# Batch loops of the two attention stages written out in straight line

### Which function is being tuned?

```python
x = x + 0.5 * ffn(layernorm(x))    # softmax attention with sinks, then 32 experts, top 4
x = x + attn(layernorm(x))         # window attention + linear attention, then an MLP
x = x + 0.5 * ffn(layernorm(x))    # the first block's weights again
# in ffn, for each sequence of 512 tokens:
h = rmsnorm(x) ; q, k, v = h @ qkv_w + qkv_b ; q, k = rope(q), rope(k)    # 16 heads of 64, 4 kv heads
logits = q @ k.T / 8, masked to a window of 128 ; attn = exp(logits - logaddexp(lse, sink))
x = x + (attn @ v) @ proj_w + proj_b
# in attn: heads of width 8
attn_out = softmax over a window of 128 ; ssm_out = elu-feature linear attention with a running sum
```

### What does the change do?

The nine loops over b in these two functions (four engines in the softmax stage, all five in the other) become Python loops, which the compiler sees as three copies of the body with b = 0, 1, 2. Every wait's value, and every address that was worked out from b, is then a constant. Conditions that told a register from a number now tell b from 0. The order of the instructions and what each waits for stay. The loops of the MLP and of the expert stages are not touched.

```diff
@@ sink_attention: DVE @@
                 rows_norm(0)
                 rope(0, None)
-                with dve.Fori(0, NB - 1) as b:
+                for b in range(NB - 1):
                     pairs(b, False)
                     rope(b + 1, b)
                 pairs(NB - 1, True)
@@ POOL @@
-                with pool.Fori(0, NB - 1) as b:
+                for b in range(NB - 1):
                     scale_heads(b)
                     rotate(b + 1)
@@ ACT @@
-                with act.Fori(0, NB - 1) as b:
+                for b in range(NB - 1):
                     pairs(b, False)
                     round_chunks(b + 1, b)
@@ PE @@
                 def turn_rows(b):
                     pe.wait_ge(normed, b + 1)
-                    if not isinstance(b, int):
+                    if b:
                         pe.wait_ge(hT_ready, b)
...
-                with pe.Fori(0, NB - 1) as b:
+                for b in range(NB - 1):
                     pairs(b, False)
                     products(b + 1, b)
@@ window_and_linear: DVE @@
-                    if not isinstance(b, int):
+                    if b:
                         dve.wait_ge(u_made, b * RES)
...
-                    if blk or not isinstance(b, int):
+                    if blk or b:
                         dve.wait_ge(featured, b * BPS + blk)
...
-                with dve.Fori(0, NB - 1) as b:
+                for b in range(NB - 1):
                     pairs(b, False)
                     products(b + 1, b)
@@ SP @@
-                with sp.Fori(0, NB - 1) as b:
+                for b in range(NB - 1):
                     place(b + 1)
@@ POOL @@
-                        if isinstance(b, int) and q >= 2:
+                        if b == 0 and q >= 2:
                             pool.wait_ge(summed, (q - 1) * SUMS)
...
-                        if isinstance(b, int):
+                        if b == 0:
 
                             return
...
-                with pool.Fori(0, NB - 1) as b:
+                for b in range(NB - 1):
                     fetch(b + 1)
                     outers(b + 1, True)
                     residual_rows(b + 1)
```

### Where does the old version spend its time?

The page is one execution under the profiler, slowest core; times in us unless marked ns, Lnnn a source line. Parts: engine busy times, 40 slices in busy tenths (PEclk is TensorE's granted clock), DMA queues, the critical chain, the costliest instruction groups (busy, mean ns, idle before and its releaser), DMA issues. The chain is left out here.

```text
span 1769.1 us, 35409 instructions
## 1 busy us (share of the span) xinstructions
PE 1246.4 (70%) x10929; PEld 865.8 (49%) x10964; DVE 1176.1 (66%) x3034; ACT 820.6 (46%) x1985; POOL 697.1 (39%) x746
## 2 busy tenths in 40 slices
PE   3798989983588616777777855798989983578600
PEld 1465656663266404546464633465656562366400
DVE  4777777766655438878887854787777766655322
ACT  1465656552444315556564631565656562444200
POOL 1614141410277458273734001614141410377475
PEclk9899999995599958989898977898989996699855
DMA  4400000000043701010000000000000000143722
GB/s 110 171 2 2 2 1 2 1 2 24 18 99 99 70 24 30 8 26 10 24 12 12 2 0 1 1 2 2 1 1 2 1 2 24 28 98 100 63 52 65
DMA packets 59889, 52.93 MB, mean 30 GB/s; under 512 B 13426, under 2 KB 51956, under 8 KB 59764
## 3 DMA queue, kind: packets, MB, share of 16 engines
q0 software_dynamic: 10240, 20.99, 7.6%
q1 hardware_dynamic: 47588, 29.16, 5.6%
q10 hardware_dynamic: 1936, 1.07, 0.2%
HBM read 33.36 MB, written 15.73 MB: 28 GB/s over the span
## 5 line engine op out<-in xcount | busy, mean ns | idle before, releaser
L639 ACT ACTIVATE f_probs<-bank,f_neg_max 128x256 f32<-128x256 f32 (+1 forms) x512 | 200.0, 446 | 87.5 <-DVE f_neg_max L493 84.3
L584 POOL TENSOR_TENSOR f_y<-f_raw,f_scale 128x1024 f32<-128x1024 f32 x32 | 60.8, 1901 | 425.2 <-DVE f_scale L529 425.2
L1117 POOL DMA_INDIRECT f_tile_rows<-rows,f_tile_tokens x192 | 183.6, 956 | 51.6 <-issue 50.2
L493 DVE TENSOR_REDUCE f_neg_max<-bank 128x2 f32<-128x512 f32 (+1 forms) x256 | 156.9, 617 | 58.5 <-PE bank L762 58.5
L500 DVE TENSOR_TENSOR f_p_low<-bank,f_p_high 128x512 f16<-128x512 f32 (+1 forms) x256 | 157.7, 616 | 45.1 <-ACT f_p_high L654 45.0
L778 PE MATMUL bank<-const,f_probs 128*128 128x128 f32 x896 | 154.1, 292 | 18.7 <-ACT f_probs L639 18.0
L654 ACT ACTIVATE f_p_high<-bank 128x512 f16<-128x512 f32 (+1 forms) x256 | 140.3, 548 | 29.0 <-PE bank L778 26.5
L1201 DVE COPY f_tile_actT<-bank 128x128 f32<-128x128 f32 x192 | 55.9, 291 | 138.2 <-PE bank L1165 137.1
L797 PE MATMUL bank<-f_v_low,f_p_high 128*128 128x65 f16 x896 | 112.3, 198 | 40.7 <-DVE f_p_low L500 37.7
L1160 PE MATMUL bank<-w_up,f_tile_rowsT 128*128 x384 | 134.0, 432 | 0.0
L797 PEld LDWEIGHTS bank<-f_v_low,f_p_high 128*128 128x128 f16 x896 | 81.6, 97 | 99.0 <-DVE f_p_low L500 47.4
(11 more groups left out here) (298 smaller groups left out, 3745.6 us busy)
## 6 DMA issues: line engine op xcount, KB each, us to landing
expert_rows<-f_tile_y SPq DMA_DIRECT2D x192, 64.0 KB
w_up<-in_L_ffn_W_up SPq DMA_DIRECT2D x2, 2048.0 KB, 12.5
f_tile_rows<-rows,f_tile_tokens POOLq DMA_INDIRECT x192, 2.7
rows<-f_rms_rows SPq DMA_DIRECT2D x8, 256.0 KB, 2.6
l_own_a<-l_dup SPq DMA_DIRECT2D x16, 128.0 KB, 2.3
l_fetched_rows<-expert_rows,l_slots POOLq DMA_INDIRECT x64, 2.5
f_c_rows<-expert_rows,route_slot POOLq DMA_INDIRECT x64, 2.5
out_dram<-x SPq DMA_DIRECT2D x1, 1024.0 KB, 5.1
```

The costliest lines, as they stand in the source:

```text
L493: dve.tensor_reduce(at, scores[n % 4][:, 0:2 * w].rearrange("p (h k) -> p h k", h=2), AX.X, ALU.max, negate=True).then_inc(maxed, 1)
L639: last = act.activation(probs[:, n % 2, h, 0:w], scores[n % 4][:, h * w:(h + 1) * w], ACT.Exp, bias=neg[:, blk, col:col + 1])
L1117: pool.indirect_dma_start(out=rows[:, j, :], out_offset=None, in_=g.rows_dram, in_offset=bass.IndirectOffsetOnAxis(ap=idx[:, j:j + 1], axi ...
```

### How long did it take before?

| | |
|---|---|
| timed runs | 1772.17 us median, 1769.44 to 1773.54 |
| the profiled execution's own time | 1770.93 us |
| its span | 1769.1 us |
| its mean granted clock of TensorE | 0.857 of full speed |
| instructions in the span | 35409 |
| busy: PE, PEld | 1246.4 us (70%), 865.8 us (49%) |
| busy: DVE, ACT, POOL | 1176.1 us (66%), 820.6 us (46%), 697.1 us (39%) |
| transfers of instructions | 1.38 MB and 0.34 MB in two queues |

### What was predicted before the run?

A batch was taken to cost what its slowest hand-over between PE, DVE and ACT costs. Savings of 5.1, 1.3, 1.8 and 0.9 us sum to 9.1 us, so 1772.2 - 9.1 = 1763 us, range 1755 to 1769 us.

### Did it help?

Faster: a run takes 0.66% less time than it did.

The changed kernel took 1760.21 us, the median of four runs (1759.88 to 1761.51). The kernel before, run beside it, took 1772.86 us (1769.44 to 1773.58). The ratio is 0.9934, with a 95% interval of 0.9917 to 0.9951: 11.7 us faster, between 8.7 and 14.7. A second set of five runs of the same kernel on another occasion gave 1758.16 us and again 0.9934 (0.9921 to 0.9948).

A forecast was written before the change was run, and what follows sets the result against it.

The forecast's parts named there:

- Taken back edges: Softmax stage's loop head: 1.27 us saved for each of four taken jumps back, 5.1 us in all.
- TensorE's branch of 3.55 us: Softmax stage's loop head: clearest price, median 3.55 us on TensorE's sequencer, part of it hidden behind matmuls already issued.
- First entries into the loop: Softmax stage: two first entries also pay ACT's table load, half taken as exposed, 1.3 us together.
- Register waits in the softmax bodies: Softmax loop bodies: constant waits save 0.3 us in each of six bodies, 1.8 us.
- The second stage: Linear and window stage: the same saving assumed for its three bodies, 0.9 us, and nothing for its loop heads.
- The way to the other side: Nine written-out batches: TensorE's sequencer runs dry fetching longer code, 32 us less 9 gained, 1795 us; slower given 0.06.

### Why was the prediction right in its range, and where its sum was off?

The forecast was 1763 us, with 1755 to 1769 us as the range. The kernel took 1760.21 us, inside the range, and 11.7 us faster than before by the ratio, where 9.1 us had been forecast. The direction and the largest term were rightly reasoned; that the sum came this near is in part luck. Of the 9.1 us, 2.2 us (the first entries and the second stage) did not come, the register waits gave 3.1 us instead of 1.8, and 3.5 us of the measured gain is in no term.

Two stretches between like instructions are used below. The head runs from a batch's last sink exponentials to the next batch's first exponentials, the body from a batch's first sink exponentials to its last.

**The main cause.** In the loop, ACT loaded its exponentials' table anew at the head of every iteration of the softmax stage, 1.28 us right before the first exponentials. The row maximum that they need was ready, so nothing else hid the load. In straight line the compiler no longer puts one there: six loads at that line became two. A run with all loops written out, into which one such load was forced at four heads, lengthened each of them from 29.54 to 30.81 us and left the other heads and the bodies as they were; a run with only ACT's loop put back did the same. Four loads of 1.28 us are 5.1 us, the largest part of the gain that was found. In the total time the forced loads cost 3.7 us, uncertain by about 4, so it is the stretches that show this cause.

**Taken back edges (jumps back to the loop's head), forecast 5.1 us.** Right in size and in place: 1.27 us for each was read from the time between DVE's last rotary sum and the first exponentials, and 1.36 us was measured, 1.28 of it the load and 0.09 us DVE's loop. The forecast had put TensorE's branch of 3.55 us beside the load and left open what it contributes. The answer is nothing at the head: with only TensorE's loop put back, its branch took 3.34 us and the head stayed at 29.53 us. TensorE still had to wait 1.88 us for the first exponentials after it, so the delay was covered. The branch was the longer of the two entries at the head, and the one that cost nothing there.

The Trainium skill, page "ScalarE: Activation LUTs", section "What ACT_TABLE_LOAD costs", puts the load at about 1283 ns and adds a drain of about 1380 ns for every switch to a different set. This case's traces show 1283 ns for each load and an added 1.28 us at the head, also where a Square root had forced a real switch, and the first exponentials start 1.30 us after the load does: of the drain nothing is seen here, and the measurement decides. By the Trainium skill, page "ScalarE activation tables: per-element evaluation and per-set limits", section "Table sets in the compiler and the runtime", the compiler places the loads block by block. The trace agrees: the load stands at the start of the loop body and is absent where the same instructions follow in straight line.

**First entries into the loop, forecast 1.3 us.** This step failed. The two loads there stayed, 2.6 us of them in the changed kernel as well, because ACT had loaded the table of a Square root before the stage. From DVE's last rotary sum to the first exponentials it is 3.53 us at these places in both kernels: nothing was gained. A load at a loop head goes with the loop only where the table is already in place.

**Register waits in the softmax bodies, forecast 1.8 us.** The mechanism was right and the term too small: 46.17 to 45.74 us is 0.43 us a body where 0.3 was read, since the rows it was read from had one decimal. Six bodies make 2.6 us. With single loops put back, TensorE's waits cost 0.29 us of it, DVE's 0.14 and ACT's none. DVE's loop adds another 0.5 us over six heads.

**The second stage, forecast 0.9 us.** This step failed. With only that stage written out the kernel was not faster (ratio 1.0013, 1.0003 to 1.0022), and the same stretch of its body, from the first to the fourth block of a batch, took 51.25 us with loops and 51.24 without. Two whole batches took 181.09 us with loops and 180.84 to 181.26 without. Nothing was forecast for its heads; a Square root stands between exponentials in each of its batches, and its eight table loads are in both kernels. The 0.9 us was carried over from another stage instead of being read from this one's rows.

**The way to the other side.** TensorE's sequencer was to run dry in each of the nine written-out batches. None of it happened: the bodies written out took 45.74 us, as the last batch did before, and the code brought in over the whole kernel grew from 1.72 to 1.84 MB only.

**What stays open.** The stretches that repeat add up to 8.2 us, all of it in the softmax stage; the timed gain is 11.7 us, with an interval of 8.7 to 14.7. With the softmax stage's four loops back and the other stage written out the kernel took 1772.28 us, against 1758.16 us with all written out: 14.1 us for these loops alone, uncertain by about 3. So what the stretches leave out is probably more than noise, and its cause was not found. A place where it can sit is the first microseconds of each batch, where TensorE's clock moves about. In straight code the same instructions took 10.5 us there at a mean granted clock of 0.84 and 11.3 us at 0.71. Behind taken back edges the two kernels with all four softmax loops had a clock of 0.63 to 0.67 in three of eight such starts (13.1 to 13.7 us), and the changed kernel in its two profiles never less than 0.72 (12.9 us at most). That the loops cause this was not shown. The kernels with one engine's loop put back lost 3.9 (ACT), 4.4 (TensorE) and 4.1 us (DVE) in the total time, where the stretches show 5.1, 1.8 and 1.4; each of those losses is uncertain by about 4 us, so it isn't settled whether TensorE's and DVE's loops cost more than their stretches say. GpSimd's loop was not put back alone.

### What carries over to other kernels?

Look at the first instruction of each engine in a loop body, ACT's above all: a table load can stand there in each iteration, even if the table is the one that was in use a moment before. What it costs depends on what its engine would have waited for. Here the row maximum was ready, and the load was paid in full. In the other stage of the kernel before, the load for the exponentials began at 739.29 us and took 1.28 us, and they still had to wait 0.86 us more for their row maximum, so that load was hidden. Where a loop's last iteration is peeled off, compare the same stretch inside the loop and in that iteration; that prices head and register waits before anything is changed, to a tenth of a microsecond, provided that it is done for each stage and with enough digits. A branch of several microseconds in a sequencer says nothing until it is seen what its engine had still to do.

### What did the runs show of the hardware?

- TensorE's sequencer took 3.3 to 3.9 us at each taken branch of its loop in the softmax stage, but 0.21 us in the loop of the second stage, and 0.08 us where it fell through; DVE, ACT and POOL took 0.04 to 0.07 us at theirs. Why the two loops differ wasn't tried.
- A difference of a few microseconds in one stage can be lost in the others. With a table load forced in at four heads the profiled span was 1.6 us over the changed kernel's, though those heads alone were 5.1 us longer; most of the rest lies behind the softmax stage's second run, where the code was the same. In two profiles of the changed kernel itself that part took 320.6 and 316.5 us. Shares of a few microseconds are best read from stretches that repeat to 0.05 us, and not from total times: 17 runs of the kernel before spread over 9 us.
